# First eight token lists fetched one by one, all 32 experts split in the dense part

## What was changed

EB goes from 7 to 8, so that the dense part splits all 32 experts; the loads and splits of the last four between the parts are dropped, and their weights come through the ring like the others. The lists of tiles 0 to 7 are read by SyncE one by one (load_list), list t after the scatters of choice t, between the loads of the first four experts. GpSimd issues gather k-1 behind the scatters of choice k. All lists are read later, in step 6 of the tiles, and serve from tile 8 on; the gathers of tiles 8 to 15 then come among the output scatters of tiles 5 to 7.

```diff
-EB = 7
-LATE = E - B * EB
+EB = 8
+SOON = 8
...
+            def load_list(t):
+
+                block_t = sp.value_load(block_no[0:1, t:t + 1], min_val=0, max_val=E * BLOCKS - 1)
+                sp.wait_ge(s_scat[t], 16 * NT)
+                sp.dma_start(soon[:, t, :], table[bass.ds(block_t * P, P), :]).then_inc(s_soon[t], 16)
+
             load_weights(0, 1)
-            sp.wait_ge(w_ld, LOADED)
-            load_weights(1, 2)
-            sp.wait_ge(w_ld, 2 * LOADED)
...
-            load_late(0)
-            load_late(1)
-            for n in range(LATE - 2):
-                sp.wait_ge(late_lo, n + 1)
-                load_late(n + 2)
-            load_weights(2, 3)
-            sp.wait_ge(w_ld, 3 * LOADED)
-            load_weights(3, 0)
-            sp.wait_ge(w_ld, 4 * LOADED)
-            sp.wait_ge(s_ready, 1)
+            sp.wait_ge(s_row, 1)
+            load_list(0)
+            for e in range(1, RING):
+                sp.wait_ge(w_ld, LOADED * e)
+                load_weights(e, (e + 1) % RING)
+                load_list(e)
+            for t in range(RING, SOON):
+                load_list(t)
+            sp.wait_ge(w_ld, LOADED * RING)
...
-            pool.wait_ge(s_ready, 1)
-            for i in range(AHEAD):
-                gather(i)
-            for i in range(TILES):
+            scatter_choices(0)
+            for k in range(1, TOPK):
+                scatter_choices(k)
+                gather(k - 1)
+            for k in range(TOPK):
+                pool.wait_ge(s_scat[k], 16 * NT)
             pool.wait_ge(s_blk, 1)
             for c in range(2):
                 n = (P, TILES - P)[c]
                 nc.gpsimd.indirect_dma_start(lists[0:n, c, :, :].rearrange("p s a -> p (s a)"), None,
...
+            gather(SOON - 1)
+            for i in range(5):
+                scatter(i)
+            for i, more in ((5, (8, 9, 10)), (6, (11, 12)), (7, (13, 14, 15))):
+                for n in more:
+                    gather(n)
+                scatter(i)
+            for i in range(SOON, TILES):
                 if i + AHEAD < TILES:
                     gather(i + AHEAD)
                 scatter(i)
...
-            for n in range(LATE):
-                q = n % 2
-                act_e.wait_ge(late_ld[q], 80 * (n // 2 + 1))
...
+            dve.wait_ge(s_tr, 1)
+            nc.vector.tensor_copy(block_no[:, :], ps[0:1, 0, 0:P]).then_inc(s_row, 1)
...
+            for q in range(SOON - 2):
+                if q + 3 < SOON:
+                    index_gather(q + 3, q + 3, True)
+                x_out(q + 2, q % 2)
+                hidden(q + 1, (q + 1) % 2)
+                h_remainder(q + 1, q + 1, 0)
+            hidden(7, 1)
+            h_remainder(7, 7, 0)
+            all_lists()
+            for q in range(SOON - 1):
+                index_gather(AHEAD + q, q)
+            x_out(8, 0)
+            step(7, 7, 0)
...
-            pe.wait_ge(late_lo, LATE)
+
+            def all_lists():
+
+                pe.wait_ge(s_lt, 2)
...
-            for q in range(AHEAD):
+            for q in range(AHEAD - 2):
                 at = step(q, q, *at, first=True)
+            loaded, at_7 = weights(7)
+            before_up(7, loaded)
+            up(7, 1, at_7)
+            turn(6, 0)
+            down(5, 1, at[0])
+            all_lists()
+            x_in(8, 0)
+            at = step(7, 7, at[1], at_7)
```

More of the change, by code:

```diff
@@ L111, in decoder_kernel @@
                    counts, pos, pay, split_w, x3_rows, table, out)
-        expert_part(nc, w1, v1, w2, eye32_c, eye16_c, tile_c, counts, pos, pay, split_w, x3_rows, table, out)
+        expert_part(nc, eye32_c, eye16_c, tile_c, counts, pos, pay, split_w, x3_rows, table, out)
 def dense_part(nc, x_in, fside, ctx_w, wq, bq, wk, bk, wv, bv, wo, bo, wg, w1, v1, w2,
@@ L1041, in _, with expert_part @@
             batch(B - 1, False)
-def expert_part(nc, w1, v1, w2, eye32_c, eye16_c, tile_c, counts, pos, pay, split_w, x3_rows, table, out):
+def expert_part(nc, eye32_c, eye16_c, tile_c, counts, pos, pay, split_w, x3_rows, table, out):
     with ExitStack() as ctx:
@@ L1060, in expert_part @@
         LOADED = 16 * PIECES
-        PLACE = 4096
+        PLACE = 8192
         TEAM = WAITING // 2
@@ L1070, in expert_part @@
         block_i = sb("block_i", [P, 2], I32)
+        block_no, soon = sb("block_no", [1, P], I32), sb("soon", [P, SOON, 2], I32)
         lists = sb("lists", [P, 2, P, 2], I32)
@@ L1077, in expert_part @@
         SLOT = WC + W2C
-        wbuf = sb("wbuf", [P, (RING + LATE) * SLOT], F16)
+        wbuf = sb("wbuf", [P, RING * SLOT], F16)
         xg = sb("xg", [P, AHEAD, 2 * D], F16)
@@ L1095, in expert_part @@
         s_pace = sem("s_pace")
[L1097 to L1103, removed]
+        s_scat, s_row, s_soon = [sem(f"s_scat{k}") for k in range(TOPK)], sem("s_row"), [sem(f"s_soon{t}") for t in range(SOON)]
         block = ctx.enter_context(nc.Block())
@@ L1156, in _, with scatter_choices @@
         def _(pool):
[L1158 to L1167, removed]
+            def scatter_choices(k):
+                for c in range(k * NT, (k + 1) * NT):
+                    nc.gpsimd.indirect_dma_start(table, bass.IndirectOffsetOnAxis(ap=pos[:, c:c + 1], axis=0),
+                                                 pay[:, c, :], None).then_inc(s_scat[k], 16)
             for g in range(2):
@@ L1184, in scatter @@
                 before_0 = pool.compute_val((v % PLACE).with_bounds(min_val=16, max_val=8 * TILES + 16))
-                before_1 = pool.compute_val((v >> 12).with_bounds(min_val=16, max_val=8 * TILES + 16))
+                before_1 = pool.compute_val((v >> 13).with_bounds(min_val=16, max_val=8 * TILES + 16))
                 pool.wait_ge(y_ok, i + 1)
@@ L1190, in scatter @@
                                              y[:, r, :], None, compute_op=ALU.add).then_inc(acc_st[team], 16)
-            pool.wait_ge(s_ready, 1)
-            for i in range(AHEAD):
-                gather(i)
-            for i in range(TILES):
+            scatter_choices(0)
[4 more added lines that the diff above has]
+                pool.wait_ge(s_scat[k], 16 * NT)
+            pool.wait_ge(s_blk, 1)
+            for c in range(2):
+                n = (P, TILES - P)[c]
+                nc.gpsimd.indirect_dma_start(lists[0:n, c, :, :].rearrange("p s a -> p (s a)"), None,
+                                             table.rearrange("(t s) a -> t (s a)", s=P),
+                                             bass.IndirectOffsetOnAxis(ap=block_i[0:n, c:c + 1], axis=0)).then_inc(s_list, 16)
+            gather(SOON - 1)
[6 more added lines that the diff above has]
+            for i in range(SOON, TILES):
                 if i + AHEAD < TILES:
@@ L1233, in step @@
                     y_out(i - 1, (r - 1) % WAITING)
-            for n in range(LATE):
-                q = n % 2
-                act_e.wait_ge(late_ld[q], 80 * (n // 2 + 1))
-                nc.scalar.copy(late13[n][:, :, 0, :], l13[:, q, :].rearrange("p (k f) -> p k f", k=KD)).then_inc(late_hi, 1)
-                nc.scalar.copy(late2[n][:, :, 0, :], l2[:, q, :].rearrange("p (a d) -> p a d", a=2)).then_inc(late_hi, 1)
             gate_tanh(0, 0)
@@ L1293, in _ @@
             link(nc.vector.tensor_tensor(before2[:, 2, :], before2[:, 0, :], before2[:, 1, :], ALU.add))
-            link(nc.vector.tensor_scalar(own[:, 1, :], own[:, 0, :], float(B * EB), None, ALU.min))
-            link(nc.vector.tensor_scalar(own[:, 3, :], own[:, 1, :], 1.0 / RING, 0.5 / RING - 0.5, ALU.mult, ALU.add))
+            link(nc.vector.tensor_scalar(own[:, 3, :], own[:, 0, :], 1.0 / RING, 0.5 / RING - 0.5, ALU.mult, ALU.add))
             link(nc.vector.tensor_scalar(own[:, 3, :], own[:, 3, :], MAGIC, MAGIC, ALU.add, ALU.subtract))
@@ L1299, in _ @@
             link(nc.vector.tensor_scalar(own[:, 3, :], own[:, 3, :], -float(RING), None, ALU.mult))
[L1300 to L1303, removed]
@@ L1304, in _ @@
             link(nc.vector.tensor_tensor(own[:, 3, :], own[:, 3, :], own[:, 0, :], ALU.add))
             link(nc.vector.tensor_scalar(own[:, 3, :], own[:, 3, :], float(PLACE), None, ALU.mult))
-            link(nc.vector.tensor_scalar(own[:, 1, :], own[:, 1, :], float(LOADED), None, ALU.mult))
-            link(nc.vector.tensor_tensor(own[:, 1, :], own[:, 1, :], own[:, 3, :], ALU.add))
+            link(nc.vector.tensor_scalar(own[:, 1, :], own[:, 0, :], float(LOADED), None, ALU.mult))
+            nc.vector.tensor_tensor(own[:, 1, :], own[:, 1, :], own[:, 3, :], ALU.add).then_inc(s_lt, 1)
@@ L1308, in _ @@
+            dve.wait_ge(s_tr, 2)
+            nc.vector.tensor_copy(order_no[:, :], ps[0:1, 2, 0:COLS])
+            nc.vector.tensor_copy(weight_no[:, :], ps[0:1, 3, 0:COLS]).then_inc(s_ready, 1)
             nc.vector.memset(listf[:, :, :], 0.0)
             link(nc.vector.memset(tokens[:, :], 0))
[L1311 to L1327, removed]
@@ L1328, in _ @@
-            dve.wait_ge(s_ready, 1)
+            def all_lists():
```

(52 more changed lines are left out.)

## The computation

```python
x = x + attn(layernorm(x))                       # 16 heads of 32, causal, ALiBi
x = x + smooth_quant_expert(layernorm(x), fside, ctx)
h = layernorm(x)                                 # T = 2048 rows
scores = softmax(h @ wg.T); weights, idx = top_k(scores, 8)      # of 32 experts
weights = weights / sum(weights)
ys = (silu(xs @ w1[e]) * (xs @ v1[e])) @ w2[e]   # rows sorted by expert, F = 192
out = x + zeros.at[token].add(ys * weight)
```

## Where the time went without the edit

| | |
|---|---|
| time, median of 3 runs (lowest to highest) | 1726.07 us (1725.61 to 1729.82) |
| profiled execution: its time, its span | 1724.87 us, 1723.0 us |
| PE, DVE, ACT, POOL busy | 1213.8, 1057.6, 609.9, 962.9 us |
| PE, tenths busy in 40 slices of 43 us | 0957675558675477745763204999999999999998 |
| split of one expert on POOL, means of L403, L405 (page), L408, L410 (groups of lines) | 2962, 3713, 2478, 2682 ns |
| attention remainder on DVE, L750, x64 | mean 2823 ns, 23.9 us idle before them in all |
| list scatter on POOL, L386, x128 | mean 977 ns |
| issue to landing of the scatters into the table, least, median, most | 4.1, 6.9, 8.9 us |

### Profiler output for the unedited kernel

How to read it: one execution, slowest core, us unless ns; L and a number is a source line. 1 busy time by engine, 2 the same in 40 slices (tenths; PEclk the granted TensorE clock), 3 DMA queues, 4 the chain that set the end, 5 groups by cost and what they waited for, 6 DMA issues and landing times. The chain is left out here.

```text
span 1723.0 us, 32776 instructions
## 1 busy us (share of the span) xinstructions
PE 1213.8 (70%) x9312; PEld 724.2 (42%) x9321; DVE 1057.6 (61%) x2640; ACT 609.9 (35%) x1074; POOL 962.9 (56%) x671
## 2 busy tenths in 40 slices
PE   0957675558675477745763204999999999999998
PEld 0435443335333254323542202555555555555554
DVE  3379666987777887679957614444444444445443
ACT  2126144054431361431614202433433344434443
POOL 1179435782436853357914463565665665666664
PEclk9975688656896657977566556999999999999999
DMA  7455315551245530256410266887887887877776
GB/s 240 136 187 178 104 38 153 183 183 56 54 75 188 185 131 25 46 133 213 158 38 0 58 123 185 179 201 193 191 212 187 189 211 191 195 160 145 131 142 93
DMA packets 158839, 245.11 MB, mean 142 GB/s; under 512 B 22176, under 2 KB 99040, under 8 KB 158736
## 3 DMA queue, kind: packets, MB, share of 16 engines
q1 hardware_dynamic: 113328, 151.78, 29.4%
q0 software_dynamic: 41104, 84.24, 24.7%
q10 hardware_dynamic: 4352, 8.45, 1.5%
HBM read 142.21 MB, written 90.24 MB: 135 GB/s over the span
## 5 line engine op out<-in xcount | busy, mean ns | idle before, releaser
L1189 POOL DMA_INDIRECT out<-y,idx_s x160 | 254.2, 1589 | 202.6 <-issue 80.4
L1449 PE MATMUL ps<-wbuf,hT 128*128 (+1 forms) x800 | 216.2, 382 | 0.0
L1426 PE MATMUL ps<-wbuf,xT 128*128 x640 | 210.3, 329 | 0.2 <-issue 0.2
L1427 PE MATMUL ps<-wbuf,xT 128*128 x640 | 210.1, 328 | 0.0
L1428 PE MATMUL ps<-wbuf,xT 128*128 x640 | 210.0, 328 | 0.0
L1341 DVE SCALAR_TENSOR_TENSOR h<-th,ps 128x192 f32<-128x192 f32 x160 | 56.5, 353 | 226.6 <-ACT th L1205 226.6
L750 DVE TENSOR_TENSOR p_lo<-p,p_hi 128x1280 f16<-128x1280 f32 x64 | 180.5, 2823 | 23.9 <-ACT p_hi L501 14.8
L1175 POOL DMA_INDIRECT xg<-x_rows,idx_g x160 | 156.9, 981 | 65.7 <-issue 31.7
L1205 ACT ACTIVATE th<-ps 128x192 f32<-128x192 f32 x160 | 52.8, 330 | 310.1 <-PE ps L1428 310.1
L386 POOL DMA_INDIRECT table<-pay,pos x128 | 125.0, 977 | 41.3 <-issue 41.3
L403 POOL TENSOR_TENSOR wst<-fw,wscb 128x1536 f16<-128x1536 f32 x28 | 82.9, 2962 | 86.7 <-DMA split_w<-wst 47.5
(11 more groups left out here) (256 smaller groups left out, 2959.0 us busy)
## 6 DMA issues: line engine op xcount, KB each, us to landing
wbuf<-split_w SPq DMA_DIRECT2D x224, 160.0 KB
split_w<-wst SPq DMA_DIRECT2D x28, 768.0 KB, 5.6
split_w<-wst SPq DMA_DIRECT2D x28, 512.0 KB, 3.8
fw<-w SPq DMA_DIRECT2D x28, 384.0 KB, 3.4
fw<-v SPq DMA_DIRECT2D x28, 384.0 KB, 4.4
act<-w SPq DMA_DIRECT2D x28, 256.0 KB, 3.3
act<-w SPq DMA_DIRECT2D x56, 128.0 KB, 3.6
xa<-x_in SPq DMA_DIRECT2D x4, 1024.0 KB, 9.7
```

What stands on the lines that cost most here:

```text
L1189: nc.gpsimd.indirect_dma_start(out, bass.IndirectOffsetOnAxis(ap=idx_s[:, r:r + 1], axis=0), y[:, r, :], None, compute_op=ALU.add).then_in ...
L1426: nc.tensor.matmul(o, hi, w_hi, start=(k == 0), stop=False)
L1427: nc.tensor.matmul(o, hi, w_lo, start=False, stop=False)
L1449: m = nc.tensor.matmul(ps[:, Y + p, :], l, r, start=(n == 0), stop=(n == 4))
```

## Forecast, written ahead of the run

VectorE's attention remainders were to bound the dense part, GpSimd's in-order issue the seam, and TensorE the tiles from the ninth on. 1726 + 17 - 8.5 gave about 1735 us, range 1718 to 1744.

## On the chip

New time over old: 1.0099, so slower.

The changed kernel takes 1744.26 us, median of 4 runs (1742.31 to 1749.2), against 1727.94 us for the kernel before (1725.61 to 1729.97). The ratio is 1.0099, interval 1.007 to 1.0128: slower by 16 us. The profiled execution took 1742.38 us, its span 1740.5 us, 17.5 us more than before.

What follows compares the result with a forecast made beforehand.

Steps and rivals of the forecast that it cites:

- this loss at about 17 us: Dense part: splitting one more expert per batch on GpSimd loses about 17 us, summed over four batches.
- 4.5, 4.5, 4.5 and 4 us for the four batches: Dense part: four attention heads that ran free slow by 1.1 us each, about 4.5 us; last batch about 4 us.
- the mechanism was the one forecast: Dense part: VectorE paces attention, and its remainders slow from 2.6 to 3.7 us per head while GpSimd splits.
- normalisation waits hide the rest of the splits: Dense part: of about 14 us per further expert with waits, whatever does not slow attention hides in normalisation waits.
- 8.5 us up to the first products of the ninth tile: Seam: the ninth tile multiplies at about 1082 instead of 1090.6, a gain of about 8.5 us.
- The mechanism was right: Seam: GpSimd issues in order, a gather behind every four scatters, each waiting for a landing scatter and a list; stalls about 17 us.
- the 67 forecast: Seam: from 986.42, 40 us of scatters, 9 of gathers and about 17 of stalls put the last scatter near 1053.
- instead of 10: Seam: five output scatters ahead of the ninth gather take 10 us.
- From the ninth tile on TensorE sets the pace as before.: Expert tiles after the seam: TensorE paces them as in the kernel before; no further gain or loss was counted.

## Review

### Why the prediction was wrong

The direction was forecast, the size was not: 1735 us, 9 more than before, were forecast, and 1744.26 were measured, 16 more, just above the range's end of 1744. In the traces the whole loss is 17.8 us at the last tile against 8.5 in the forecast's sum: the dense part lost 1.8 us more than forecast, the seam gave back 0.8 less, and the tiles lost 6.6 where nothing was forecast.

**Main cause: GpSimd's work on the eighth expert in the dense part.** It moved the start of the expert part by 18.8 us (985.77 to 1004.60). With that expert's four operations cut to 8 columns and all its loads and stores kept, the start fell back to 987.00 and the kernel to 1722.4 us, ratio 0.9989 (0.9969 to 1.0008) to the kernel before. The forecast had this loss at about 17 us, near in sum but not in its parts. It expected 4.5, 4.5, 4.5 and 4 us for the four batches; the second normalisations show 6.6, 5.7, 3.8 and 2.7 (199.98 to 206.60, 431.86 to 444.17, 664.04 to 680.12, 889.74 to 908.51).

- In the second to fourth batches the mechanism was the one forecast: remainders of attention that ran at 1.49 us after the last split now run beside one, at 2.57 to 3.85 us. Over all 64 this is 198.7 us against 180.5; 12.2 of these 18.2 us show in the second normalisations of the three batches. The Trainium skill, SBUF — State Buffer, section "SBUF: two separate sides", says that a VectorE instruction with two SBUF inputs and a GpSimd instruction that reads SBUF contend for one pair of ports. The trace agrees: the remainder has two such inputs, and its time falls back to 1.49 us once the splits end.
- In the first batch it was another. In the kernel before, attention there was already over at 178 us, before the splits ended at 184, so no remainder was left to slow. The forecast said that normalisation waits hide the rest of the splits. They did not here: GpSimd issues in order, the scale of the next normalisation stood behind the eighth split until 197.96 us (186.65 before), and VectorE waited 11.90 us for it instead of 1.42. The wait alone is not the price: with the eighth expert's operations cut to 8 columns they still stood behind their loads and VectorE waited 10.60 us, but the scale came 5.7 us earlier than in the changed kernel (192.22) and so did the second normalisation (200.88 against 206.60). About 1 of this batch's 6.6 us was there before the splits began.

**The seam gave back about what was forecast, by errors that cancel.** Forecast were 8.5 us up to the first products of the ninth tile; there it gave 9.4 (95.4 us after the start of the expert part instead of 104.8), and 7.7 up to the next tile's gate product (tile 9, counted from 0). The mechanism was right: gathers stand behind scatters and lists (stalls of 7.69, 3.53 and 4.65 us at the first, third and seventh gather). But the last table scatter left 60.9 us after the start (1004.60 to 1065.5) instead of the 67 forecast, and the five output scatters ahead of the ninth gather took 16.2 us (1075.88 to 1092.06) instead of 10. GpSimd sat idle for 7.30 us ahead of the fifth; by the code it is the first of the second expert and waits until all scatter-adds of the first have landed. The ninth tile's 12 up products then ran at 0.32 us each instead of 0.16, which took back 1.9 us: the granted clock was 0.50 (1.2 GHz) from 1100 to 1104 us, after TensorE had been busy 3.38 us of the 14 before; from 1104 to 1130 it was 0.99 (2.4 GHz).

**The step that failed: "From the ninth tile on TensorE sets the pace as before."** The tiles lost 6.6 us more. Tiles 109 to 139 took 123.7 us instead of 118.6, as the weights of the last four experts now come through the ring beside them (179 GB/s against 143), where they used to lie ready. With those four loads cut to a few numbers the same tiles took 118.8 us, and the kernel 1737.33 (ratio 1.0072 against 1.0099, intervals that overlap). TensorE did not set the pace there: beside the loads, scatter-adds landed later (a median 6.2 us after issue, 5.1 once the loads had ended), so an expert's first one came 8.0 to 8.7 us after the one ahead of it at tiles 115, 120 and 126, against 5.7 to 5.9 in the kernel before and 5.8 with the loads cut. VectorE waits by the code for earlier scatter-adds, and TensorE waited 2.9 us for VectorE in this stretch, which it did not in the kernel before or with the loads cut. The remaining 1.5 us, between tiles 9 and 109, are less than these kernels differ there: 418 to 425 us over five traces, the longest with eight splits and the old seam. That spread stays open.

With eight splits and the old seam the kernel took 1748.6 us, ratio 1.0134, against 1.0099 for the whole change: these times do not tell the two apart (the intervals, 1.0091 to 1.0178 and 1.007 to 1.0128, overlap). That the rebuilt seam pays back part of the dense loss is seen in the traces: up to tile 9 it gave 7.7 us, the old seam behind eight splits lost 1.8. With the eighth expert's operations cut it gave just under 10 us, of which the tiles lost 5.7 again.

### What to carry to other kernels

Work that looks free because an engine is idle has three prices to read first: which instructions of a neighbour slow down while it runs (compare their durations inside and outside it), what stands behind it in its own in-order queue, and whether the slack is there in every pass of the loop, not only in the last one looked at. A stage that shows its matrix engine 99% busy can still be only a few microseconds of buffering away from its transfers: data that used to be resident and now streams is a term of the sum. And on an engine that issues in order, an early start's requests may be better put ahead of anything that waits for a transfer to land; no run here tried that order.

### What was not expected of the hardware

GpSimd and VectorE slow each other: the second weight remainder (L405) took 3.10 us alone and 4.23 beside attention, as the attention remainder went from 1.49 to as much as 3.87. The 2.5 MB of loads and stores per batch for the eighth expert cost at most 1.2 us over four batches when GpSimd's work on them was cut. The rise from 143 to 179 GB/s beside the tiles, at a DMA share of 0.81 instead of 0.76, came with 5 us in 119. Scatter-adds land later beside weight loads: in the kernel before, an expert's first one came 6.6 to 9.2 us after the one ahead of it up to tile 106, and 5.6 to 5.9 us from tile 110 to tile 139, when the last load had been issued (1512 us). In the changed kernel they landed a median 6.2 us after issue beside the last loads (1528 to 1608 us) and 5.1 behind them (1612 to 1652).
